# Sorted expert FFN: residual and layer norm on sorted tiles, the first bias on VectorE, a later turn of reloaded tiles, slots taken in the tail

**Profiler page.** The page is one execution under the profiler, slowest core; times in us unless marked ns, Lnnn a source line. Parts: engine busy times, 40 slices in busy tenths (PEclk is TensorE's granted clock), DMA queues, the critical chain, the costliest instruction groups (busy, mean ns, idle before and its releaser), DMA issues. The chain is left out here.

```text
span 956.4 us, 11755 instructions; the slowest of 8 cores (951.6 to 956.4 us)
## 1 busy us (share of the span) xinstructions
PE 718.9 (75%) x3816; PEld 489.4 (51%) x3816; DVE 555.8 (58%) x1629; ACT 355.9 (37%) x954; POOL 317.6 (33%) x360
## 2 busy tenths in 40 slices
PE   3579999789685958999389655365995598389792
PEld 2445444368563944555369545243775365247441
DVE  1867576445499987776461379737445332772324
ACT  2237666444251227776012240122542022125232
POOL 0554344210335434454081149414003323300120
PEclk9779999979777979999589765586997799599675
DMA  8200000000000007000000140000001400000000
GB/s 208 82 0 2 1 1 1 1 1 0 1 1 0 1 0 232 0 1 1 1 0 1 33 144 0 0 1 1 1 1 26 83 18 26 23 0 3 1 0 5
DMA packets 12415, 21.55 MB, mean 23 GB/s; under 512 B 2420, under 2 KB 10484, under 8 KB 11460
## 3 DMA queue, kind: packets, MB, share of 16 engines
q1 hardware_dynamic: 11620, 19.28, 7.5%
q0 software_dynamic: 736, 1.53, 0.5%
HBM read 18.14 MB, written 2.67 MB: 22 GB/s over the span
## 5 line engine op out<-in xcount | busy, mean ns | idle before, releaser
L294 POOL TENSOR_TENSOR stats<-stats,minus_half 128x4 f32<-128x4 f32 (+2 forms) x45 | 43.5, 984 | 279.7 <-DVE stats L268 202.7
L1037 POOL TENSOR_TENSOR in_L2w<-in_L2w,inv 128x308 f32<-128x308 f32 x72 | 50.4, 701 | 82.9 <-DVE inv L1009 80.4
L1000 DVE TENSOR_REDUCE nmax<-psum 128x4 f32<-128x308 f32 x72 | 34.1, 473 | 42.7 <-PE psum L852 29.0
L852 PE MATMUL psum<-kblock,qT 128*128 128x308 f32 x144 | 55.1, 469 | 4.1 <-ACT in_L2w L939 1.6
L1712 POOL TENSOR_TENSOR prob<-prob,inv 128x385 f32<-128x385 f32 (+1 forms) x48 | 41.9, 874 | 45.2 <-DVE inv L1692 45.1
L892 PE MATMUL psum<-in_L2w,placed_values 128*32 128x512 f32 (+3 forms) x120 | 53.4, 567 | 0.6 <-ACT in_L2w L955 0.6
L955 ACT ACTIVATE in_L2w<-psum 128x384 f32<-128x384 f32 x72 | 35.7, 501 | 40.3 <-PE psum L865 40.2
L1585 PE MATMUL psum<-QK,XT 128*128 128x385 f32 (+1 forms) x96 | 42.4, 532 | 1.8 <-POOL prob L1706 1.4
L1127 PE MATMUL psum<-h_parts,signs 128*128 128x512 f32 x160 | 40.0, 403 | 0.7 <-ACT XT L434 0.7
L1609 PE MATMUL psum<-pT,in_L2w 128*128 128x512 f32 (+1 forms) x80 | 40.4, 593 | 0.0
L865 PEld LDWEIGHTS psum<-in_const,in_L2w 128*128 128x128 f32 x216 | 26.7, 145 | 22.7 <-issue 10.1
(11 more groups left out here) (575 smaller groups left out, 1966.8 us busy)
## 6 DMA issues: line engine op xcount, KB each, us to landing
in_L2w<-in_L2w_dram SPq DMA_DIRECT2D x2, 2048.0 KB, 12.3
in_L1wi<-in_L1wi_dram SPq DMA_DIRECT2D x1, 2048.0 KB, 9.8
in_L1wo<-in_L1wo_dram SPq DMA_DIRECT2D x1, 2048.0 KB, 15.5
in_L<-in_L_dram SPq DMA_DIRECT2D x1, 1988.0 KB, 12.2
in_L<-in_L_dram SPq DMA_DIRECT2D x1, 1280.0 KB, 20.0
in_L<-in_L_dram SPq DMA_DIRECT2D x1, 1028.0 KB, 14.5
X<-in_x_dram SPq DMA_DIRECT2D x4, 256.0 KB, 4.8
switch_sorted_x<-in_L1wo SPq DMA_DIRECT2D x1, 990.0 KB, 10.0
```

What stands on the lines that cost most here:

```text
L294: pool.tensor_tensor(st[j][0:n_rows, 0:tiles, 9], st[j][0:n_rows, 0:tiles, 8], k.half[0:n_rows, 0:tiles], ALU.pow).then_inc(S["ln_rs"], 1)
L852: ins = pe.matmul(bank(u % 4)[:, 0:SC], qT[j][:, t * P:(t + 1) * P], kblock[j][:, HG * hg:HG * hg + HG, :].rearrange("p h n -> p (h n)"), ...
L1000: dve.tensor_reduce(nmax[:, u % R, :], bank(u % 4)[:, 0:SC].rearrange("p (h n) -> p h n", n=CTX), AX.X, ALU.max, negate=True).then_inc(S[" ...
L1037: pool.tensor_tensor(prob[:, u % R, :, :], prob[:, u % R, :, :], rep(inv[:, u % R, :], 2, CTX), ALU.mult).then_inc(S["norm"], 1)
```

**Timings so far.**

| | before |
|---|---|
| time, median of 3 runs | 957.45 us |
| the profiled execution's own time | 958.44 us |
| its span on the slowest core, core 0 | 956.4 us (the 8 cores: 951.6 to 956.4) |
| TensorE busy | 718.9 us, 75% |
| VectorE busy | 555.8 us, 58% |
| ScalarE busy | 355.9 us, 37% |
| GpSimd busy | 317.6 us, 33% |
| the stage l2_switch and take_slots | about 735 to 826 us |
| TensorE busy from 772 to 809 us | 36.82 of 37.00 us, granted clock 1.00 |
| VectorE busy from 772 to 809 us | 12.47 us |
| TensorE busy from 809 to 826 us | 1.97 of 17.00 us, granted clock 0.62 |
| one scatter of 128 rows, issued by GpSimd | 0.96 us |
| power of the variances on GpSimd in this stage | 0.72 to 1.15 us |

**Reference program.**

```python
def _layernorm(x, axis=-1, eps=1e-05):
    m = jnp.mean(x, axis=axis, keepdims=True)
    v = jnp.var(x, axis=axis, keepdims=True)
    return (x - m) / jnp.sqrt(v + eps)

def _L2_ffn_ref(x, W1, b1, W2, b2, Wr, br):
    E, D, H = (8, 128, 512)
    B, S = (4, 512)
    TEMPERATURE = 1.0
    routing_logits = (x @ Wr + br) / TEMPERATURE
    routing_probs = jax.nn.softmax(routing_logits, axis=-1)
    indices = jnp.argmax(routing_probs, axis=-1)
    out = jnp.zeros_like(x)
    num_experts = W1.shape[0]
    for i in range(num_experts):
        mask = (indices == i).astype(x.dtype)[..., None]
        xi = x * mask
        h = jax.nn.relu(xi @ W1[i] + b1[i])
        out = out + (h @ W2[i] + b2[i])

x = _layernorm(x + _L2_ffn_ref(x, W1, b1, W2, b2, Wr, br), axis=-1)
```

**Patch.**

- The zeros and spare numbers are written, stored and awaited in l2_perceiver; the three things that used the buffers involved move elsewhere.
- b1 is turned once in l2_linear_attention, stored as rows in DRAM, and copied to all 128 partitions (2 MB) in l2_perceiver. VectorE adds the tile's row to the up product as it takes it from PSUM, at an address read from a register; ScalarE does the Relu when it takes the turned tile.
- The turn of reloaded tiles 4 to 7 moves from ahead of the up product of tile 2 to behind the down product of tile 1.
- The residual is added on sorted tiles: for tiles 0 to 3 by a product with the identity, for the others by VectorE from the reloaded rows. Statistics and scaling are done per tile on VectorE, the power per pair of tiles on GpSimd, ahead of the scatter.
- The fetched rows are the new X. They are turned at once, and the two slots are picked from X on VectorE and turned by TensorE in the same stage.
- The sum over the ternary weights moves behind the routing, and their rounding is cut into nine steps of 512 columns, one a tile.

```diff
 def take_slots(k):
-    nc, w = k.nc, k.w
-    S = k.signals("part")
-    with k.scratch(), nc.Block(no_gpsimd_drain=True) as block:
-        part = k.tmp("part", [P, 4, P])
-        @block.vector
-        def _(dve):
-            first, second = w["slot_first"], w["slot_second"]
-            for s in (0, 1):
-                (a, b) = (SLOT_TILES[0][s], SLOT_TILES[1][s])
-                dve.tensor_scalar(part[:, s, :], k.X[OWN][:, a, :], first, None, ALU.mult)
-                dve.tensor_scalar(part[:, 2 + s, :], k.XT[OWN][:, a * P:(a + 1) * P], first, None,
-                                  ALU.mult).then_inc(S["part"], 1)
-            dve.wait_ge(S["part"], 2)
-            for s in (0, 1):
-                b = SLOT_TILES[1][s]
-                dve.scalar_tensor_tensor(out=k.Xslots[:, s, :], in0=k.X[OWN][:, b, :], scalar=second,
-                                         in1=part[:, s, :], op0=ALU.mult, op1=ALU.add)
-                dve.scalar_tensor_tensor(out=k.XTslots[:, s, :], in0=k.XT[OWN][:, b * P:(b + 1) * P], scalar=second,
-                                         in1=part[:, 2 + s, :], op0=ALU.mult, op1=ALU.add)
+    assert k.slots_taken
...
-    N_B1, N = E * FC, E * FC + E
-    ROUNDS = ((0, 16, 4), (16, 32, 0), (32, 40, 4))
     def __init__(self, k, S):
         self.k, self.S = k, S
-        k.expert_rows = self.rows = k.group["L1"][:, :].bitcast(BF16)[0:3, 0:self.N * P]
-        at = self.N * P // 2
+        k.expert_rows = self.rows = k.group["L1"][:, :].bitcast(BF16)[0:3, 0:E * P]
+        k.b1_rows = k.nc.dram_tensor("b1_rows", [E * FC, P], F32, kind="Internal").ap()
+        k.b1_written, k.b1_loaded, k.zeros_written = k.sem("b1_written"), k.sem("b1_loaded"), k.sem("zeros_written")
+        self.b1 = k.tmp("b1_turned", [E * FC, P])
...
+        act.wait_ge(S["b1_ps"], 1)
+        act.activation(self.b1[:, :], k.psum[0:E * FC, 0, 0:P], ACT.Copy).then_inc(S["b1_turned"], 1)
...
+        pe.transpose(k.psum[0:E * FC, 0, 0:P], w["b1"], w["ident"]).then_inc(S["b1_ps"], 1)
...
+    def sync(self, sp):
+        sp.wait_ge(self.S["b1_turned"], 1)
+        sp.dma_start(self.k.b1_rows, self.b1[:, :]).then_inc(self.k.b1_written, 16)
...
-                k.have(pool, "vec")
-                table.split_b1(pool)
...
+class SortedRows:
+    TOKENS = 2 * T
+    TILES = (TOKENS + E * (P - 1)) // P
+    ROW = D + 4
+    def __init__(self, k):
+        k.sorted = self
+        self.dram = k.nc.dram_tensor("switch_sorted_x", [self.TILES * P, self.ROW], F32, kind="Internal").ap()
+        self.rows = k.group["L1wo"][:, 0:self.TILES * self.ROW].rearrange("p (t n) -> p t n", n=self.ROW)
+        self.ids = self.rows[:, :, D].bitcast(I32)
...
-        pT = [k.group["L1wi"][:, j * T:(j + 1) * T] for j in L]
+        pT = [k.group["L1"][:, T + j * T:T + (j + 1) * T] for j in L]
+        sorted_zero = SortedRows(k)
...
+            @block.sync
+            def _(sp):
+                sp.dma_start(k.group["L1wi"][:, :], rep(k.b1_rows.rearrange("a n -> (a n)"), 0, P)).then_inc(k.b1_loaded, 16)
+                sp.wait_ge(S["blank"], 2)
+                sp.dma_start(sorted_zero.dram.rearrange("(t p) n -> p t n", p=P), sorted_zero.rows).then_inc(k.zeros_written, 16)
...
+                pool.memset(sorted_zero.rows, 0.0).then_inc(S["blank"], 1)
+                pool.wait_ge(S["blank"], 1)
+                pool.iota(sorted_zero.ids, [[P, SortedRows.TILES]], base=SortedRows.TOKENS, channel_multiplier=1).then_inc(S["blank"], 1)
...
-    UNITS = ((0, 0, NT), (1, 0, NT // 2), (1, NT // 2, NT))
+    S["scattered"] = k.sem("switch_scattered")
+    UNITS = ((1, 0, NT // 2), (1, NT // 2, NT), (0, 0, NT))
...
+    pair_of = lambda n: (n + 1) // 2
+    ring = lambda n: (n + 1) % RING
...
-                sp.wait_ge(S["zeros"], 1)
-                sp.dma_start(sorted_x.rearrange("(t p) n -> p t n", p=P), Xs[:, :, :]).then_inc(S["zeroed"], 16)
                 sp.wait_ge(S["placed"], 16 * NB)
...
-                    sp.dma_start(y[j][:, a:b, :], y_rows[first:first + (b - a) * P, :].rearrange("(t p) n -> p t n", p=P)
+                    sp.dma_start(X[j][:, a:b, :], y_rows[first:first + (b - a) * P, :].rearrange("(t p) n -> p t n", p=P)
...
-                    pe.matmul(bank(n % 2), XsT[:, n * P:(n + 1) * P], W1[:, bass.ds(e * FF, FF)], start=True, stop=False)
-                    pe.matmul(bank(n % 2), k.ones16[0:3, :], rows[:, bass.ds(e * FF, FF)], start=False,
+                    pe.matmul(bank(n % 2), XsT[:, n * P:(n + 1) * P], W1[:, bass.ds(e * FF, FF)], start=True,
                               stop=True).then_inc(S["h_ps"], 1)
...
-                        pe.wait_ge(S["y_sb"], n - 1)
+                        pe.wait_ge(S["y_in"], n - 1)
                     out = bank(4 + n % 2)[:, 0:D]
                     for f in range(FC):
                         pe.matmul(out, hT[:, n % 2, f * P:(f + 1) * P], W2[:, bass.ds(e * FF + f * D, D)],
                                   start=(f == 0), stop=False)
-                    pe.matmul(out, k.ones16[0:3, :], rows[:, bass.ds(e * D + REST_AT, D)], start=False,
+                    if n < GROUP:
+                        pe.matmul(out, XsT[:, n * P:(n + 1) * P], w["ident"], start=False, stop=False)
+                    pe.matmul(out, k.ones16[0:3, :], rest_rows[:, bass.ds(e * D, D)], start=False,
                               stop=True).then_inc(S["y_ps"], 1)
                 for n in range(TILES + 2):
-                    if n % GROUP == 2 and n // GROUP + 1 < LOADS:
+                    if n % GROUP == 2 and 2 <= n // GROUP + 1 < LOADS:
                         turn_x(n // GROUP + 1)
                     if n < TILES:
                         up(n)
+                    if n == 1:
+                        pe.wait_ge(S["absum"], 1)
+                        pe.matmul(bank(7)[:, 0:3], w["ones"], ternary.absum[:, :], start=True, stop=True).then_inc(S["total"], 1)
                     if 0 <= n - 1 < TILES:
                         turn_h(n - 1)
                     if 0 <= n - 2:
                         down(n - 2)
+                    if n == GROUP - 1:
+                        turn_x(1)
                 for u, (j, a, b) in enumerate(UNITS):
-                    pe.wait_ge(S["x_tok"], u + 1)
+                    pe.wait_ge(S[f"fetched{u}"], 16)
                     for t in range(a, b):
                         ins = pe.transpose(bank(u)[:, t * P:(t + 1) * P], X[j][:, t, :], w["ident"])
                     ins.then_inc(S["x_ps"], 1)
+                pe.wait_ge(S["slots_x"], 1)
+                for s in (0, 1):
+                    ins = pe.transpose(bank(3)[:, s * P:(s + 1) * P], k.Xslots[:, s, :], w["ident"])
+                ins.then_inc(S["slots_ps"], 1)
...
-                for n in range(TILES + 2):
-                    if n < TILES:
-                        act.wait_ge(S["h_ps"], n + 1)
-                        if n >= 2:
-                            act.wait_ge(S["hT_ps"], n - 1)
-                        act.activation(h[:, n % 2, :], bank(n % 2), ACT.Relu).then_inc(S["h"], 1)
-                    if n >= 2:
-                        act.wait_ge(S["y_ps"], n - 1)
-                        act.activation(ys[:, n - 2, :], bank(4 + n % 2)[:, 0:D], ACT.Copy).then_inc(S["y_sb"], 1)
+                def copy_x(g):
+                    many = len(in_load(g)) * P
+                    act.wait_ge(S["xT_ps"], g + 1)
+                    act.activation(XsT[:, g * GROUP * P:g * GROUP * P + many], bank(6 + g % 2)[:, 0:many],
+                                   ACT.Copy).then_inc(S["xT"], 1)
+                copy_x(0)
+                for n in range(1, TILES + 1):
+                    if n % GROUP == 2 and 2 <= n // GROUP + 1 < LOADS:
+                        copy_x(n // GROUP + 1)
+                    act.wait_ge(S["hT_ps"], n)
+                    if n >= 3:
+                        act.wait_ge(S["y_ps"], n - 2)
+                    act.activation(hT[:, (n - 1) % 2, :], bank(2 + (n - 1) % 2), ACT.Relu).then_inc(S["hT"], 1)
+                    if n == GROUP - 1:
+                        copy_x(1)
...
-                k.have(dve, "L3")
-                ternary.sums(dve).then_inc(S["absum"], 1)
+                for j in L:
+                    dve.wait_ge(S["x_high"], j + 1)
+                    dve.tensor_tensor(x_part[1][:, j * NT:(j + 1) * NT, :], X[j][:, :, :],
+                                      x_part[0][:, j * NT:(j + 1) * NT, :].bitcast(F32), ALU.subtract).then_inc(S["x_low"], 1)
...
+                dve.wait_ge(S["map"], 1)
+                _, chosen = nc.values_load_multi_w_load_instructions(
+                    expert_of[0:1, :], engines=[mybir.EngineType.DVE], min_val=0, max_val=E - 1,
+                    skip_runtime_bounds_check_because="a count of at most 8 expert ends, clamped to 7 by VectorE")
+                k.have(dve, "L3")
+                ternary.sums(dve).then_inc(S["absum"], 1)
+                dve.wait_ge(k.b1_loaded, 16)
+                for n in range(TILES + 4):
```

(163 more changed lines are left out.)

28 lines of the change are left out of this document (5 added, 23 removed).

**Forecast.** TensorE was taken to bound the sorted expert stage's loop, with a serial tail behind it. Head 8 + loop 2.5 - way to the scatter 4 + behind the fetch 6.5 = 13 us won, so 944.5 us, range 940 to 950.5.

**Effect.** The edit saved 1.4% of the run time.

The kernel now takes 943.89 us, the median of 4 runs (943.42 to 944.35), beside 957.5 us for the kernel before, the median of 4 runs (957.2 to 957.55, and one of 971.96). The ratio is 0.9859, with a 95% interval of 0.984 to 0.9878, so 13.6 us were won. That is 1.4% of the kernel. The profiled execution of after took 943.83 us. Its span was 942.0 us on the slowest core, now core 7 (the 8 cores: 934.9 to 942.0).

A forecast was written before the change was run, and what follows sets the result against it.

The forecast's parts named there:

- Head: Sorted expert stage up to tile 4: TensorE passes tiles 0 to 3 before needing the reload; 8 us won.
- the reload comes about 1.9 us sooner: Head of the sorted expert stage: with zeros stored a stage earlier, the reload comes about 1.9 us sooner, near 761.
- Loop: Tiles 4 to 14: the bias product's 0.32 us a tile goes, 3.5 us in all, counted as 2.5 us won.
- The deduction: Loop: 3.5 us counted as only 2.5, as VectorE has about 2.4 to 2.8 us of work in a tile.
- Way to the last scatter: After the last product: residual, statistics, power, scalings and two scatters take some 5.5 us, not 1.7; 4 us lost.
- Behind the fetch: Stage's end after the fetch: 11.1 us shrinks to landing, transposes, copy and slots, about 4.5; 6.5 us won.
- The stages that took over work: Earlier stages: the b1 rows' store, the 2 MB load and the blanks fall where DMA queues are idle.
- The way to a slower end: Loop: VectorE's in-order queue, waiting on GpSimd, sets a tile at about 4.1 us, ending near 960; slower 0.04.

**Why the prediction was right.**

The time was forecast at 944.5 us and came at 943.9, and the direction was right. The main cause is that the sorted expert stage, whose head and loop TensorE sets, fell from 89.1 to 74.9 us, because TensorE has less to do there and waits less. The bias product that left it is the largest single part: with it put back alone the stage was 6.7 us longer, and a tile took 3.01 us again instead of 2.55. The later turn of the reloaded tiles is the next: with it put back alone the stage was 5.6 us longer. Picking the slots inside the stage is worth 2.2 us. For the norm ahead of the scatter no gain can be seen: with it put back the stage was 0.3 us shorter, less than the cores differ. The forecast added up four terms: the head of the stage (up to h of tile 4, that is VectorE or ScalarE taking that tile's up product), the loop from there to the last product, the way from there to the last scatter, and what follows that scatter. Each had the right sign and was off in size, by 1.1 to 2.0 us; the errors add up to 1.4 us, of which differences elsewhere in the kernel, too small to resolve, took back about half. So that the time was met within 0.6 us is partly luck.

- **Head, 8 us forecast, 6.9 measured.** The mechanism held: TensorE does most of tiles 0 to 3 while the reload is under way. But I took the start of tile 4 from the slowest core, where the zero store and the reload landed latest: h of tile 4 came there 38.8 us into the stage, on the median core 36.4. On that core the head did win 8.8. About half of its lag was the clock, which the forecast didn't name: from the turn of load 1 (reloaded tiles 4 to 7) to h of tile 4 this core took 10.7 us at a granted clock of 0.72, the others about 9.5 us at 0.82. The step "the reload comes about 1.9 us sooner" was read from that core too and holds for it at best: the first scatter started 1.7 us sooner on it and 0.9 us sooner on the median core. With only the turn put back ahead of tile 2, load 1 was turned 25.9 us into the stage where the kernel before had 26.9, so 1.0 us sooner, and part of that comes from the indices, which are ready 0.5 us earlier on the cores that waited for them already. Putting the zero store back alone didn't delay the scatter at all, so what the early store brings stays open.
- **Loop, 2.5 us forecast, 4.5 measured.** I counted 0.32 us a tile, the distance from the bias product to the next, and took 1 us off for VectorE. A tile lost 0.46 us. The missing 0.14 us lies mostly at the up product: the turn of h now starts 0.96 us after it, and the weights for it are loaded while the up product still runs (at 786.34 for 1.12 us, the load at 786.88, on the slowest core), where before the small product started 1.05 us after the up product and the turn 0.32 us later. The Trainium skill, "TensorE: Matmul & The Clock Gate", section "Step-by-step: what each phase is for", says that TensorE pulls weight loads ahead of running products; these rows agree. The deduction was the other miss. I gave VectorE 2.4 to 2.8 us of work in a tile; in the loop it was busy 21.95 of 31.90 us, about 1.8 us a tile, and was no brake. What did cost time in the loop, 0.45 us, is two identity products for the residual, which I had left out: with residual and norm put back behind the fetch, and so without them, the loop took 30.1 us instead of 30.6.
- **Way to the last scatter, 4 us lost forecast, 5.2 measured.** The chain of residual, statistics, power, scaling and two scatters was right. Counted as I had, from the end of the last product to the end of the last scatter, it took 6.8 us on the slowest core where I had 5.5. I had put nothing for GpSimd's queue, in which the pair before stands ahead of the last power; that keeps it until 800.05, 1.05 us after its input.
- **Behind the fetch, 6.5 us won forecast, 8.2 measured**, counted from the last scatter on. The first fetched unit is now two tiles, not four, and is used 4.4 us after the scatter, not 5.2; from there to the next stage it is 4.1 us instead of 11.5. I had put 4.5 for this stretch, not far off, and nothing for the smaller first load. The scatter itself is waited for as long as before (2.25 and 2.27 us from the start of the last one to the issue of the fetch); what shrank is the time from the issue to the first use, 2.94 to 2.27 us.
- **What the tail's 3 us are made of** the forecast didn't ask. The runs say: the slots 2.2 us (with them put back into a stage of their own the tail took 16.9 us, not 14.7), and the norm's new place 0.3, which its identity products take back in the loop. No run undid the smaller first load; the 0.5 us left fit the 0.7 by which the first fetched unit came sooner after the issue of the fetch. The slots still cost VectorE five instructions instead of eight; what went is the start of a stage of their own, and a place where nothing else ran.
- **The stages that took over work were left alone.** The stage begins at 735.8 us after, 735.4 before, on the median core: no cost of the store of b1's rows, their 2 MB load and the writing of zeros, which earlier stages took over, can be seen. As the forecast assumed, the DMA engines had been nearly idle in those stages: on core 0 of the kernel before their share was 0.02 at most from 560 to 735 us.
- **The way to a slower end didn't come about.** It had VectorE's queue, with its waits for GpSimd, set a tile at 4.1 us; a tile took 2.55, and TensorE was busy for all of the loop's 31.90 us.

**What to carry to other kernels.**

In a stage where TensorE is busy without a gap, even a product of three rows is paid in full and more: 0.46 us a tile here, where its own distance to the next was 0.32, as the weights of the turn behind it were no longer loaded ahead. An addition that another engine makes while it empties PSUM cost nothing here: VectorE took the up product in 0.69 us with the addition and in 0.69 us as a plain copy, and it stayed below TensorE's time per tile. Put a wait for a reload behind all the work that doesn't need it; here the wait cost itself and then a stretch near half clock. Moving work from behind a DMA round trip to ahead of it gains only what can be hidden in the loop: the last tile's share still stands in the chain, here 5.2 us for 5.6.

**What the hardware showed that was not expected.**

- Behind a wait of 4.1 us on TensorE the next 5.7 us ran at a granted clock of 0.54: a tile took 4.73 us there and 2.77 us at 1.00, so the clock cost about 2 us beyond the wait. The kernel before paid this too, with 0.68 over the 9 us after its wait on core 0.
- The zero store, 990 KB at the start of the stage, landed after 7.5 to 10.0 us on the cores of the kernel before and after 5.2 to 7.4 us when the same store was put back into the changed kernel and the cores had drifted apart. That the drift is the reason is not shown.
- From the start of the last scatter to the first use of a fetched row it took 4.2 to 4.6 us on every core of every variant with a first load of two tiles, whatever the work before it. The Trainium skill, "DMA: Bandwidth & Descriptors", section "Anatomy of one DMA — SWDGE (gpsimd) path", puts most of a DMA's fixed time of about 2 us into the receipt from memory. The rows agree as far as they go: on core 7 GpSimd was done with the last scatter at 803.72 and the fetch, which waits for its landing, was issued at 805.03, 1.3 us later.
